# A selection step on VectorE is placed after the first round of the next head's search

## The diff under test

`select` of an odd head h is called inside the search of head h+1, behind its first round (two MAX8 and two MATCH_REPLACE8), in place of ahead of that search. Head 15's stays at the turn's end. Its wait on VectorE's own steps is now for the last step of head h's search (`limit[0]`), and not for the latest step issued. Seven of the eight selections of a turn move.

```diff
                                     last[t] = ch.step(dve.match_replace(work[:, t, :], top[:, h % 2, t, r, :],
                                                                         src, NEG))
+                            if r == 0 and h % 2 == 0 and h:
+                                select(h - 1)
                             if r % 2:
                                 point(4 * h + r // 2)
                             if r == 5 and h % 2:
                                 invert_sums(h - 1)
+                        limit[0] = ch.n
...
+                    limit = [0]
+
                     def select(h):
 
                         dve.wait_ge(e1_ready, h + 1)
-                        ch.after(ch.n)
+                        ch.after(limit[0])
...
-                        if now is not None and h % 2:
-                            select(h)
+                    if now is not None:
+                        select(H1 - 1)
```

## The computation

```python
scores = jnp.einsum('bhid,bhjd->bhij', q, k) * SCALE
scores = scores + jnp.einsum('bhid,ijd->bhij', q, rel_k)
top_vals = jax.lax.top_k(scores, TOPK)[0]          # TOPK = 64
threshold = top_vals[..., -1:]
scores = jnp.where(scores < threshold, -jnp.inf, scores)
attn = jax.nn.softmax(scores, axis=-1)
...
for i in range(ORDER):                             # ORDER = 3
    a_v = jnp.einsum('bhij,bhjd->bhid', attn, v_curr)
```

## The kernel as it stood

| of the profiled execution | value |
|---|---|
| its own time, and its span | 3797.17 us, 3795.1 us |
| VectorE busy | 3458.8 us (91% of the span) |
| TensorE busy | 2923.5 us (77%) |
| GpSimd busy | 1965.2 us (52%) |
| ScalarE busy | 1882.1 us (50%) |
| VectorE idle for other engines, 400 to 3400 us of the span: longest entry | 10.9 us, for the turn's start |
| the same: second entry | 5.4 us, line 1773 for ScalarE |

### Its profile

One profiled execution on the slowest core, in us unless ns is written; L12 is line 12 of the kernel. 1 busy time (PEld: TensorE's weight loads), 2 busy tenths in 40 slices (PEclk: granted clock), 3 DMA queues, 4 the chain that ended last, 5 costly groups with the idle time before them and its releaser, 6 DMA issues. The chain is left out here.

```text
span 3795.1 us, 65967 instructions
## 1 busy us (share of the span) xinstructions
PE 2923.5 (77%) x18104; PEld 1932.9 (51%) x18104; DVE 3458.8 (91%) x14013; ACT 1882.1 (50%) x6025; POOL 1965.2 (52%) x3174
## 2 busy tenths in 40 slices
PE   2668878778887888787787878887888878865676
PEld 2445555555555555555555555555555545543323
DVE  6699999999999999999999999999999999999212
ACT  1345555555555555555564555555555645543100
POOL 1336565655655565656565565556565555554100
PEclk9688989898988888888988898898888898887667
DMA  6022223232322222232223222232223222234399
GB/s 199 37 87 89 84 84 95 80 94 76 95 84 81 90 90 90 81 95 79 94 80 93 81 89 83 88 97 76 93 79 95 81 89 81 87 120 137 116 389 318
DMA packets 362023, 396.18 MB, mean 104 GB/s; under 512 B 88851, under 2 KB 350518, under 8 KB 359734
## 3 DMA queue, kind: packets, MB, share of 16 engines
q1 hardware_dynamic: 357046, 387.78, 32.1%
q10 hardware_dynamic: 4608, 4.20, 0.3%
HBM read 202.62 MB, written 189.27 MB: 103 GB/s over the span
## 5 line engine op out<-in xcount | busy, mean ns | idle before, releaser
L1751 DVE MAX8 top<-shared 128x8 f32<-128x256 f32 x3456 | 1286.1, 412 | 0.0
L1759 DVE MATCH_REPLACE8 shared<-top,shared 128x256 f32<-128x256 f32 x3072 | 1232.6, 409 | 0.0
L1387 ACT ACTIVATE shared<-bank 128x512 f32<-128x512 f32 (+2 forms) x800 | 382.1, 486 | 460.5 <-PE bank L1285 174.5
L1315 PE MATMUL bank<-shared 128*64 128x256 f32 x3072 | 497.2, 452 | 57.3 <-ACT shared L1387 48.8
L992 POOL TENSOR_SCALAR shared<-shared,rsum 128x256 f32<-128x256 f32 x512 | 239.8, 481 | 575.8 <-DVE rsum L1773 550.5
L974 POOL TENSOR_SCALAR shared<-scores,top 128x256 f32<-128x256 f32 x256 | 293.4, 1146 | 293.6 <-DVE top L1749 280.8
L984 POOL TENSOR_SCALAR spare<-spare,rsum 128x128 f32<-128x128 f32 (+1 forms) x512 | 227.8, 464 | 236.1 <-DVE rsum L1653 236.1
L1315 PEld LDWEIGHTS bank<-shared 128*64 128x64 f32 x3072 | 217.2, 156 | 257.0 <-issue 146.5
L966 POOL TENSOR_TENSOR scores<-scores,rel_in 128x512 f32<-128x512 f32 x256 | 323.1, 1284 | 16.2 <-ACT scores L1387 14.4
L1273 PE MATMUL bank<-xnT,wqk 128*128 128x256 f32 x1024 | 305.1, 451 | 26.1 <-ACT xnT L1387 26.1
L1528 ACT ACTIVATE shared<-scores,nmax 128x256 f32<-128x256 f32 x512 | 241.3, 497 | 84.5 <-POOL nmax L946 76.7
(11 more groups left out here) (213 smaller groups left out, 6718.6 us busy)
## 6 DMA issues: line engine op xcount, KB each, us to landing
rel_scr<-rel_sb SPq DMA_DIRECT2D x256, 383.0 KB, 2.5
rel_in<-rel_scr SPq DMA_DIRECT2D x256, 256.0 KB, 3.0
att_scr<-shared SPq DMA_DIRECT2D x256, 256.0 KB, 2.1
shared<-att_scr SPq DMA_DIRECT2D x256, 127.0 KB, 2.2
spare<-in_w SPq DMA_DIRECT2D x18, 1024.0 KB, 13.8
w<-in_w SPq DMA_DIRECT2D x18, 1024.0 KB, 12.7
fc<-in_w SPq DMA_DIRECT2D x14, 1024.0 KB, 13.0
wqk<-in_w SPq DMA_DIRECT2D x7, 1024.0 KB, 14.0
```

What stands on the lines that cost most here:

```text
L1315: ins = pe.matmul(outs[i], v, probsT1[:, i, kc, :], start=(kc == 0), stop=(k > 0 and kc == NT - 1))
L1387: act.activation(dst, src, ACT.Copy, **kw).then_inc(done, 1)
L1751: last[t] = ch.step(dve.max(top[:, h % 2, t, r, :], src))
L1759: last[t] = ch.step(dve.match_replace(work[:, t, :], top[:, h % 2, t, r, :], src, NEG))
```

## Timing with the edit

Change in run time: -1.6%.

The changed kernel takes 3737.56 us (3736.83 to 3739.05, 4 runs), the kernel before 3798.43 us (3797.05 to 3802.99, 4 runs) on the same chip. The ratio is 0.9838, with a 95% interval of 0.9821 to 0.9855: 60.9 us less. The span of the profiled execution falls from 3795.1 to 3734.8 us, by 60.3 us.

What follows compares the result with a forecast made beforehand. The prediction took VectorE to bound the kernel in the turns. Its terms, 96 + 9 - 22 - 18 = 65 us gained, gave 3735 us, range 3690 to 3780.

Steps and rivals of the forecast that it cites:

- main step: VectorE's selection and GpSimd's two additions hold each other up on SBUF; behind the next head's first round the additions are over.
- VectorE bounds the turns: In the turns VectorE is busy nearly without a gap, so what shortens its stream shortens the time.
- The size of the gain: VectorE's selection: 129 us excess, 113 us in selections that move, less 15% for GpSimd's other pieces: 96 us gained.
- The wait for VectorE's own latest step: Idle time ahead of VectorE's selection, 10.6 us, of which the move gains 9 us.
- The next search now waits for the first addition: VectorE's next search begins about 2 us earlier and waits 0.2 us for GpSimd, times 112 moved selections: 22 us lost.
- the last term: Odd head scaled some 1.5 us later against VectorE's pace; TensorE's transposes already wait for that scaling: 18 us allowed as loss.
- The way to the other side: Later scaling delays TensorE's transposes and next scores; VectorE waits 1.2 us more than gained per moved selection: near 3830 us; slower 0.08.

## Review

### Why the prediction was right, and where a step of it missed

The prediction was 3735 us (3690 to 3780), measured were 3737.56 us. Its main step was that the selection, an instruction of VectorE with two inputs in SBUF, is held while GpSimd adds the relative scores, and that a place after the next search's first round finds GpSimd done. That is the main cause, and the runs show it from both sides. The selection's 256 instructions fell from 250.4 to 138.1 us when it was moved. With the additions cut to 8 of 512 columns they fell to 116.5 us with the selection unmoved, and the move was then worth 10.4 us instead of 60.9. With one more GpSimd operation placed under the moved selection the kernel was back at 3802.64 us, where the kernel before took 3798.11 us. With only the additions moved out of the way the kernel took 3739.32 us.

Step by step:

- VectorE bounds the turns: it holds. With the additions cut and nothing moved, the selection's instructions took 133.9 us less and the kernel 132.5 us less.
- The size of the gain, 113 us of excess in the selections that move, less 15% for those that still meet GpSimd: 96 us forecast, 112.3 us measured. The deduction was too large. None of the selections that moved meets the additions any more; the 30 instructions that do, 1.00 us each, are those of head 15, which did not move. 85 meet other work of GpSimd, and take 0.59 us in place of 0.48.
- The wait for VectorE's own latest step: 9 us forecast, 8.9 us measured (10.6 to 1.7 us of idle).
- The next search now waits for the first addition: the mechanism was right, 22 us forecast; its wait for the additions went from nothing to 30.9 us, and with the turns' start the group's idle time rose by 36.3 us. The forecast took 0.2 us for every head. In five of the seven heads it is 0.21 us; in head 8 there is next to none, and in head 6 it is 0.9 us, 13.9 us in all. The long selection had hidden this wait: while it was held, the additions it was waiting out were the ones that the search needs.
- The step that missed is the last term, 18 us allowed for a later scaling of the odd head, read off TensorE's transposes, which waited 27.7 us for the scaling before. The scaling did come later, but TensorE did not stand idle longer for it: 21.3 us now. Instead the inversion of the even head's sums waits 20.3 us longer for ScalarE's exp. The 18 us had no working behind them, and that the size came near is chance. With the additions cut, where VectorE is faster by some 130 us, the same wait is only 9.6 us, and 16.3 us with the selection moved; with one more GpSimd operation ahead of the scaling it is 40.4 us, and 60.1 us with the scaling put behind the additions. So it goes up wherever GpSimd's scaling comes later, and not simply with VectorE's pace.
- The path of this wait can be read in part. The whole rise lies in two heads of a turn: head 6 from 5.7 to 16.9 us, head 14 from 0.0 to 9.1 us. In the changed kernel the exp there begins 0.8 us or more after GpSimd's cut, so it does not wait for that. In all six kernels that were traced it begins 2.6 us (head 6) and 4.4 us (head 14) after TensorE's product of the two heads before, in the median over the turns, since ScalarE has to carry off that product first. Counted from the start of the search of head 14, the odd head's scaling ends 2.2 us later than before, its transposes 2.1, the product 2.2 and the exp 2.2 us later (means of 14 turns). So the later scaling does come back through the transposes, as an exp that is late. In head 6 the four shifts are 2.1 us each, but some 15 us of other work lie between transposes and product, and what carries the delay across them was not isolated and stays open.
- The way to the other side, TensorE late with the next scores by more than the gain, did not come about. Its price was also worked out wrongly: waiting 1.2 us more than it gains in each of 112 selections would add 134 us, and not the 30 us that 3830 us stands for; those fit a wait of 1.2 us in all, against the 105 us gained.

The Trainium skill, "SBUF — State Buffer", section "Who interferes with whom", states that a VectorE instruction with two SBUF inputs contends with a GpSimd instruction that reads SBUF. It states that a VectorE instruction with at most one SBUF input, outside the 2-port modes, doesn't. It calls the shared ports an exclusive lock, and says that the order of issue decides which engine blocks. The trace agrees on the first two: the selection took 1.42 us on average where it overlapped the additions and 0.475 us alone, while MAX8, with one input, has a mean of 412 ns before and after. On the order it agrees in part, as the last section shows.

The idle time of 10.6 us ahead of the selection is the same in the three kernels that leave it at its old place, where it waits for the step just issued. The 112 selections that moved saved 8.9 us of it, 79 ns each. The Trainium skill, "VectorE: DVE Perf Modes", section "The DRAIN you can't avoid", measured the same time for eight copies with a semaphore after each and with one after the last only. Here the idle time went when the wait for the step just issued did, and for this kernel the measurement decides; but place and wait were changed together, so no run shows the price of the wait alone.

### What to carry to other kernels

Where one instruction of a bounding engine has a median far above its minimum, look at what the other engines run beside it before counting its time as work: here 250.4 busy us held some 130 us of waiting, and no wait in the profile said so. This instruction of VectorE, with two inputs in SBUF, wanted a moment at which GpSimd was not adding, and either of the two could be moved: 60.9 us with the selection moved, 58.8 us with the additions moved. Expect a part of such a gain to come back, since a held instruction can hide the waits that come next: here 112.3 us in the instruction became 60.9 us in the time.

### What was not expected of the hardware

Nearly all of the loss lay on VectorE, but not all, and which engine was held went with the moment at which the selection began. GpSimd's additions took a mean of 1284 ns before and 1281 ns after, when most no longer met a selection, and its scaling 481 and 478 ns. Two GpSimd operations back to back left no gap for an instruction that came late: in the timeline of before the selection began at 1503.85, near the end of the first addition, and lasted to 1505.43, 0.28 us after the second. 94 selections of that trace began like this, less than 0.1 us ahead of the first addition's end, and all were held over both.

The other order occurs too. After the change, in the selection of head 15:

```profile
1635.95 2.68 POOL L966 TENSOR_TENSOR scores<-scores,rel_in 128x512 f32<-128x512 f32 x2
...
1636.99 0.52 DVE L1785 SCALAR_TENSOR_TENSOR shared<-scores,top,shared 128x256 f32<-128x256 f32 x1
...
1637.44 1.48 DVE L1785 SCALAR_TENSOR_TENSOR shared<-scores,top,shared 128x256 f32<-128x256 f32 x1
```

Here the first half began 0.24 us ahead of the first addition's end, and went ahead of the second addition: that addition took 1.45 us, where additions that met no selection took 1.27 us, and the selection's second half was held behind it. This is so in 15 turns after the change. In the trace before it, 16 instructions of the selection that began 0.24 us or more ahead of the first addition's end went ahead of the second addition in the same way. So GpSimd is held up as well when it comes second; the means hide it.
